# Four adds moved from DVE to POOL, DVE's order changed, and one mask matmul per bank in an image-and-token network

## The diff under test

POOL adds the first four calls' two products, between two steps of its selection; a new semaphore `units_added` counts these adds, and `weighed` counts only the second four calls. DVE's two bias operations move from ahead of the maxima to behind the probabilities' copies. The mask is added by one matmul of 512 columns per bank in place of four of 128. Of the four 512-column fillers behind the selection matmuls, two and one of 256 columns are left.

```diff
@@ sync
-                    sp.wait_ge(sem("weighed"), B)
+                    sp.wait_ge(sem("weighed"), B // 2)
@@ gpsimd
             of_four(pick[:, 44:45], pick[:, 12:16], ALU.max)
+            for n in range(4):
+                pool.wait_ge(sem("unit_products"), n + 1)
+                tt(weighed[n], weighed[n], unit_tmp[n % 2], ALU.add).then_inc(sem("units_added"), 1)
 
             link(ts(pick[:, 16:20], pick[:, 12:16], pick[:, 44:45], -float(SETS), ALU.is_equal, ALU.mult))
...
-            pool.wait_ge(sem("weighed"), B)
+            pool.wait_ge(sem("weighed"), B // 2)
             pool.wait_ge(sem("s1_ps"), 4)
             nc.gpsimd.memset(mdiag[:, :, :], 0.0).then_inc(sem("zeroed"), 1)
@@ tensor
+                mm(ps[:, 4 + g, :].rearrange("p (h n) -> p h n", h=4), mask1[:, 0, :], mask1[:, 1:2, :].to_broadcast([P, 4, P]),
+                   start=True, stop=False)
                 for h in range(4 * g, 4 * g + 4):
                     at = ps[:, 4 + g, (h % 4) * P:(h % 4 + 1) * P]
-                    mm(at, mask1[:, 0, :], mask1[:, 1, :], start=True, stop=False)
-                    ins = mm(at, qsb[:, h, :], ksb[:, h, :], start=False, stop=True)
+                    ins = mm(at, qsb[:, h, :], ksb[:, h, :], start=False, stop=(h % 4 == 3))
...
-            keep_clock(3, 4)
+            keep_clock(3, 2)
+            keep_clock(3, 1, N)
             pe.wait_ge(sem("prob_ready"), 1)
...
             pe.wait_ge(sem("probT"), 1)
-            pe.wait_ge(sem("weighed"), B)
+            pe.wait_ge(sem("units_added"), 4)
+            pe.wait_ge(sem("weighed"), B // 2)
@@ vector
-            def add_products(n):
-                dve.wait_ge(sem("unit_products"), n + 1)
-                V.tensor_tensor(weighed[n], weighed[n], unit_tmp[n % 2], ALU.add).then_inc(sem("weighed"), 1)
-
             for n in range(4):
                 dve.wait_ge(sem("xheads"), 2 * n + 2)
                 if n >= 2:
-                    dve.wait_ge(sem("weighed"), n - 1)
+                    dve.wait_ge(sem("units_added"), n - 1)
                 other_product(n, unit_tmp[n % 2])
                 own_product(n, weighed[n]).then_inc(sem("unit_products"), 1)
-                if n:
-                    add_products(n - 1)
             other_product(4, turned[0]).then_inc(sem("turned_products"), 1)
-            add_products(3)
-            dve.wait_ge(sem("weighed"), 4)
+            dve.wait_ge(sem("units_added"), 4)
             for n in range(5, B):
                 other_product(n, turned[n - 4]).then_inc(sem("turned_products"), 1)
-            for n in range(4, B):
+            def own_straight(n):
+
                 dve.wait_ge(sem("turned_products"), n - 3)
                 own_product(n, two(n)).then_inc(sem("weighed"), 1)
 
-            dve.wait_ge(sem("u_ready"), 1)
-            link(V.tensor_reduce(dc_bias[:, 0:1], dc_tmp[:, :], AX_X, ALU.add))
-            link(V.tensor_scalar(dc_bias[:, 1:2], dc_bias[:, 0:1], col["proj_skip_b"], col["dc_row"], ALU.add, ALU.mult))
+            for n in range(4, B):
+                own_straight(n)
             for g in range(4):
...
             ins.then_inc(sem("probT"), 1)
+            dve.wait_ge(sem("u_ready"), 1)
+            link(V.tensor_reduce(dc_bias[:, 0:1], dc_tmp[:, :], AX_X, ALU.add))
+            link(V.tensor_scalar(dc_bias[:, 1:2], dc_bias[:, 0:1], col["proj_skip_b"], col["dc_row"], ALU.add, ALU.mult))
             dve.wait_ge(sem("specT_ps"), 1)
```

## The program it belongs to

```python
x = x + _L0_conv_ref(_gn(x), ...)
x = x + _L1_conv_ref(_gn(x), ...)          # the change acts here
t = _to_tokens(x)
t = t + _L2_attn_ref(_ln_t(t), ...)
t = t + _L2_ffn_ref(_ln_t(t), ...)
t = t + _L3_attn_ref(_ln_t(t), ...)
t = t + _L3_ffn_ref(_ln_t(t), ...)

def codano_forward(x, ...):                # the core of _L1_conv_ref
    ...
    k = fno_layer(tokens_norm, key_w, ..., (Hs, Ws))
    q = fno_layer(tokens_norm, query_w, ..., (Hs, Ws))
    v = fno_layer(tokens_norm, value_w, ..., (H, W))
    dprod = softmax(einsum('bhtd,bhsd->bhts', qf, kf) / scale)
    attn = einsum('bhts,bhsd->bhtd', dprod, vf)
    attn = fno_layer(attn, proj_w, proj_skip_w, proj_skip_b, (H, W))
    ...
```

## Where the time went without the edit

| | |
|---|---|
| time, median of 3 runs | 374.38 us (374.15 to 376.06) |
| the profiled execution, its time | 373.7 us |
| its span | 371.9 us |
| mean granted TensorE clock | 0.978 |
| busy PE, DVE, ACT, POOL | 337.8, 255.1, 177.2, 92.1 us |
| weighing on DVE (timeline) | 62.40 to 86.24 us |
| scores on PE (timeline) | 81.1 to 86.8 us |
| `choose` written by POOL (timeline) | 72.37 us |

### Profiler output for the unedited kernel

How to read it: one execution, slowest core, us unless ns; L and a number is a source line. 1 busy time by engine, 2 the same in 40 slices (tenths; PEclk the granted TensorE clock), 3 DMA queues, 4 the chain that set the end, 5 groups by cost and what they waited for, 6 DMA issues and landing times.

```text
span 371.9 us, 7403 instructions
## 1 busy us (share of the span) xinstructions
PE 337.8 (91%) x2993; PEld 195.9 (53%) x2993; DVE 255.1 (69%) x511; ACT 177.2 (48%) x368; POOL 92.1 (25%) x166
## 2 busy tenths in 40 slices
PE   4969789999999999899999999999999999998880
PEld 2454255456465666357955555555555555554370
DVE  4785759998154486400065789999989899864967
ACT  2576269522464531000023467766776776664240
POOL 3876069705120100000000001121112112125206
PEclk9988999999999999999989999999999999999996
DMA  7900010001220000000000000000000000000000
GB/s 246 415 2 3 0 31 2 0 0 46 83 96 1 2 4 3 0 0 2 0 2 2 0 3 2 2 3 2 2 2 3 2 3 2 2 1 2 0 2 29
DMA packets 5046, 9.27 MB, mean 25 GB/s; under 512 B 2322, under 2 KB 2962, under 8 KB 4626
## 3 DMA queue, kind: packets, MB, share of 16 engines
q1 hardware_dynamic: 5012, 8.79, 6.7%
HBM read 8.51 MB, written 0.54 MB: 24 GB/s over the span
## 4 chain that ended last, share of the span: by engine, by line
PE 63%; DVE 25%; POOL 4%; ACT 2%; issue 2%; DMA 1%; SPq 0%; DVEq 0%; POOLq 0%; ACTq 0%
PE ps L1202 17%; PE ps L1223 9%; PE ps L1175 8%; PE ps L881 4%; PE ps L1214 3%; PE ps L1208 2%; DVE arena L1508 2%; PE ps L1044 2%; PE ps L1089 2%; PE ps L1196 2%; POOL arena L629 2%; PE ps L1060 1%; DVE wT L1451 1%; DVE negm L1690 1%; PE ps L1234 1%
## 5 line engine op out<-in xcount | busy, mean ns | idle before, releaser
L1690 DVE TENSOR_REDUCE negm<-ps 128x2 f32<-128x512 f32 x128 | 85.4, 675 | 15.7 <-PE ps L1202 14.5
L806 ACT ACTIVATE probT<-ps 128x512 f32<-128x512 f32 x128 | 69.5, 594 | 40.7 <-PE ps L1208 40.7
L1208 PE MATMUL ps<-zmax,wq 32*128 32x256 f32 x512 | 75.8, 400 | 0.0
L1202 PE MATMUL ps<-wq,zr 32*128 32x256 f32 x512 | 73.3, 400 | 0.0
L1202 PEld LDWEIGHTS ps<-wq,zr 32*128 32x128 f32 x512 | 46.3, 184 | 27.2 <-DVE negm L1690 14.3
L613 POOL TENSOR_TENSOR o<-raw,recipT 128x256 f32<-128x256 f32 x32 | 23.5, 734 | 119.0 <-DVE recipT L1712 98.4
L1208 PEld LDWEIGHTS ps<-zmax,wq 32*128 32x128 f32 x512 | 47.9, 184 | 2.2 <-issue 1.2
L881 PE MATMUL ps<-inv,pack_c 128*128 128x512 f32 (+2 forms) x100 | 45.3, 573 | 0.9 <-DVE stat L1420 0.9
L1223 PE MATMUL ps<-probT,zp 128*32 128x256 f32 x512 | 40.5, 389 | 0.8 <-ACT raw L812 0.8
L1175 PE MATMUL ps<-u,arena 128*128 128x512 f32 (+42 forms) x128 | 29.9, 395 | 0.3 <-DVE u L1668 0.3
L881 PEld LDWEIGHTS ps<-inv,pack_c 128*128 128x128 f32 x100 | 17.8, 197 | 16.9 <-issue 14.8
(11 more groups left out here) (335 smaller groups left out, 576.1 us busy)
## 6 DMA issues: line engine op xcount, KB each, us to landing
pack_p<-in_p SPq DMA_DIRECT2D x1, 1372.5 KB, 10.7
fwd<-in_fwd SPq DMA_DIRECT2D x1, 1024.0 KB, 8.6
inv<-in_inv SPq DMA_DIRECT2D x1, 1024.0 KB, 13.1
x<-mix_shifted SPq DMA_DIRECT2D x4, 256.0 KB
fwd<-mix_shifted SPq DMA_DIRECT2D x4, 256.0 KB
kq_fwd<-in_kq_fwd SPq DMA_DIRECT2D x1, 768.0 KB, 6.5
mphi<-in_mphi SPq DMA_DIRECT2D x1, 512.0 KB, 11.2
pack_c<-in_c SPq DMA_DIRECT2D x1, 351.5 KB, 4.7
```

The lines of the kernel that those rows point to most:

```text
L806: nc.scalar.activation(probT3[:, h % 8, :], ps[:, 3 + h % 3, :], ACT.Exp, scale=float(C) ** -0.5).then_inc(sem("exp3"), 1)
L1202: return mm(ps[:, score_bank(h), t * N:(t + 1) * N], zr[r, q // 4 * N + t * P:q // 4 * N + (t + 1) * P], wq[r, q % 8, :], start=True, stop ...
L1208: return mm(ps[:, 3 + h % 3, c * N:(c + 1) * N], wq[r, q % 8, c * P:(c + 1) * P], zmax3[r, q % 2, :], start=True, stop=True, tile_position ...
L1690: V.tensor_reduce(negm[:, h // 4 % 2, :, 32 * (h % 4)], ps[:, score_bank(h), :].rearrange("p (t n) -> p t n", t=2), AX_X, ALU.max, negate= ...
```

## A guess before measuring

DVE was taken to bound the stretch up to the first attention's probabilities. Adds and products in series (8.0 - 4.6 - 0.4 = +3.0 us) and PE's later transposes (1.2 us) gave 378.6 us, range 375.2 to 382.5.

## Measured

The edit cost 1.8% of the run time.

| | before | after |
|---|---|---|
| time, median | 375.03 us (374.15 to 376.06) | 382.25 us (380.71 to 382.49) |
| ratio, 95% interval | | 1.0185 (1.016 to 1.021) |
| profiled execution, its span | 373.7, 371.9 us | 380.71, 378.5 us |
| weighing on DVE, first product to last | 62.40 to 86.24 us | 62.99 to 90.57 us |
| `choose` written by POOL | 72.37 us | 92.78 us |

The change is 1.85% slower. Counted from the first product, the unit matmuls start 6.1 us later (37.14 in place of 31.05 us): 3.0 us of it until the probabilities are ready, and 3.1 us more until PE uses them. From there to the end of the span both kernels take 278.4 us. The 0.6 us by which the weighing itself starts later arose in a part that the change leaves alone; over the six profiled executions shown here that start lies anywhere from 62.40 to 64.00 us.

A forecast was written before the change was run, and what follows sets the result against it.

The forecast's parts named there:

- DVE's products and POOL's adds run in series: Weighing before the first attention's softmax: POOL's four adds cost 8.0 us, less 4.6 and 0.4 us off DVE, +3.0 us.
- An operation on two SBUF tiles takes 0.42 us alone: Evidence for turns at SBUF: DVE's 128x256 multiply took 0.65 us beside a POOL multiply, 0.42 us alone.
- The selection comes near 91 us and PE stands for 5 us: POOL's selection follows the adds, so PE, done with scores at about 86 us, waits 5 us for its matrix.
- The lower clock costs 0 to 4 us, taken as 1.2: On PE, selection matmuls and fillers at a lower clock delay the probabilities' transposes by 0 to 4 us, taken as 1.2.
- The mask matmuls and fillers are PE work that does not end last here: On PE before the first attention's probabilities: this work was taken not to end last; no size given.
- The way to a faster end was that POOL's adds run beside the products unhindered: Faster case: 5.0 us leave DVE, PE's scores bound the maxima, about 372 us; faster by over 0.5% had chance 0.10.
- the PE term: The delay of the probabilities' transposes by selection matmuls and fillers at a lower clock, 0 to 4 us, taken as 1.2.

## Afterwards

### Why the prediction was right, and which terms were off

The main cause of the loss: the four adds moved to POOL, which share SBUF with DVE's products by turns, and which hold up POOL's selection until PE stands and its clock falls. With the adds alone put back on DVE, the kernel took 375.67 us, ratio 1.0022 to the kernel before, where the whole change took 382.25 us, ratio 1.0185.

- *DVE's products and POOL's adds run in series: 8.0 us of POOL for 4.6 us of adds and 0.4 us of bias arithmetic, +3.0 us.* Right in its mechanism, and the probabilities were ready 3.0 us later, counted from the first product; that the size met so well is in part luck. DVE lost 8.7 us and not 8.0 to the four adds, three times by a product that took 2.75 to 2.83 us in place of 0.68, once by 2.32 us of waiting. Against that, its own adds had cost 5.0 us with their waits, and the last multiply of the softmax, no longer beside a POOL multiply, took 0.43 us in place of 0.65. The Trainium skill, "SBUF — State Buffer", section "Who interferes with whom", states that a DVE instruction with two SBUF inputs contends with a GpSimd instruction that reads SBUF; by that rule, the trace agrees (2.83 in place of 0.68 us). In a run with four temporaries, where DVE waited for no add, the reductions of PSUM beside an add kept their 0.69 us.
- *An operation on two SBUF tiles takes 0.42 us alone.* A misread row that did no harm: it ran beside a POOL memset (3.51 us from 87.16 us), not alone. The changed kernel shows the same, 0.42 and 0.43 us beside a memset of 3.51 us; so POOL's memset, which reads no tile, did not hold DVE up as POOL's adds did.
- *The selection comes near 91 us and PE stands for 5 us.* Right in kind, a little low: 92.78 us and 6.1 us without a matmul. The selection's own steps took 10.8 us, most of them beside DVE's products, and 4.35 us in the run with four temporaries, where DVE had finished.
- *The lower clock costs 0 to 4 us, taken as 1.2.* The term that was mis-sized. The transposes started 3.2 us after the probabilities were ready, in the kernel before 0.05 us: 92.8 us for the selection, 3.75 us for its matmuls at half clock, then the fillers, which stand between them and the transposes. At full clock selection matmuls and fillers of this length took 4.03 us (in the run with the adds alone back on DVE), here 6.17 us; by this estimate some 2.1 us are the clock, and the other 1.1 us the late selection with the fillers in the way. With seven fillers ahead of the wait and none behind it, the clock stayed at 1.00, the transposes started 0.05 us behind the probabilities, and the kernel took 378.0 us, ratio 1.0097.
- *The mask matmuls and fillers are PE work that does not end last here.* This step failed for the fillers. In the changed kernel they ran on the path, 2.59 us of the chain. With the adds back on DVE they were too short: PE stood 1.61 us ahead of the transposes, the granted clock was 0.76 behind them, and the first sixteen unit matmuls took 3.41 in place of 1.92 us. With the four old fillers put back as well the ratio went from 1.0022 to 0.998.
- *The way to a faster end was that POOL's adds run beside the products unhindered.* They did not: with four temporaries, so that DVE waits for no add, POOL's first add took 18.45 us, until DVE's products were through. The probabilities were then ready 28.4 us after the first product, 1.5 us earlier than in the kernel before, but the selection behind the adds came 4.2 us after them, and the kernel took 379.61 us.

The forecast of 378.6 us was 3.7 us low, and the measured 382.25 us lies just inside the upper bound of 382.5. Of the 3.7 us about 2 are the PE term. Another 0.65 us lies in the time before, taken as 374.38 us and measured as 375.03 beside the change. In the profiled executions 0.6 us lay ahead of the weighing, in code that did not change, at granted clocks of 0.70 and 0.75 in place of 0.83 and 0.80. What remains, about 0.5 us, was not isolated.

### What to carry to other kernels

Before moving work from DVE to POOL, look at what DVE reads meanwhile: beside products of two SBUF tiles POOL's adds cost DVE 8.7 us for 4.6 us saved, and beside reductions of PSUM they cost it nothing that the rows show. Then look at what stands behind the moved work in POOL's own list: here a selection that had been ready 14 us early came 6 us late. No run put the selection ahead of the adds, which would be the next thing to try. Fillers that look like spare PE work should reach the end of the wait that they cover: here those that ended 1.61 us short of it cost 0.4%. When a stage is moved, measure them again.

### What the runs showed of the hardware that had not been expected

POOL can be kept out far longer than one DVE instruction. With no waits on DVE's side, the add that POOL began at 65.29 us ended at 83.74 us, after the remaining products that DVE ran back to back, though all but the one then running had begun after it. In the changed kernel two of the adds got in at the first boundary between products, 0.4 us after their start. What decides a boundary was not settled: the adds kept out, one in each of three runs, had begun 0.23 us after the product then running, those that got in 0.15 or 0.16 us after it, and no run varied this alone. The Trainium skill, "SBUF — State Buffer", section "SBUF: two separate sides", states that of a DVE instruction with two SBUF inputs and a GpSimd instruction that reads SBUF the one that starts first gets the shared port pair for its whole length, and that the other fully blocks; the 18.45 us row does not fit that, and the measurement decides.

The length of a gap on PE alone does not tell the clock behind it. After 1.61 us without a matmul the granted clock was 0.76 in the run with the adds on DVE, while after 2.92 us in the run with four temporaries the selection matmuls ran at 1.00 (1.95 us). The windows of the second run, around that gap:

```profile
92.50:95.40 2.90, 0.01 (x1) 0.00 (x0) 0.00 (x0) 0.00 (x0) 2.25 (x8) 1.00 0.17 64
95.40:98.00 2.60, 2.57 (x8) 1.23 (x8) 0.29 (x2) 0.00 (x0) 2.60 (x1) 1.00 0.00 0
```
